# Layer 0 of a three-layer edge convolution: early gathers of source rows, places looked up by one-hot products, and destination rows in pairs

**Profiler page.** How to read it: one execution, slowest core, us unless ns; L and a number is a source line. 1 busy time by engine, 2 the same in 40 slices (tenths; PEclk the granted TensorE clock), 3 DMA queues, 4 the chain that set the end, 5 groups by cost and what they waited for, 6 DMA issues and landing times.

```text
span 2128.6 us, 38152 instructions
## 1 busy us (share of the span) xinstructions
PE 1444.8 (68%) x6587; PEld 743.6 (35%) x6587; DVE 1279.3 (60%) x3305; ACT 1265.4 (59%) x2823; POOL 1567.2 (74%) x1662
## 2 busy tenths in 40 slices
PE   6850888766666667688988888688888888800000
PEld 2320444333333333344444444344444444400000
DVE  7980665333333333566666666466666666668877
ACT  7960555444444444455555555466666666678888
POOL 7777777777777776677777777577777777667776
PEclk9985999889888888899999999899999999955555
DMA  7859997323232222344344344255555555545555
GB/s 165 173 137 303 264 274 187 66 63 65 60 64 62 62 62 57 72 80 78 79 81 78 79 81 78 57 102 107 106 104 107 106 103 107 102 127 156 157 152 138
DMA packets 498184, 239.60 MB, mean 113 GB/s; under 512 B 346219, under 2 KB 467824, under 8 KB 498152
## 3 DMA queue, kind: packets, MB, share of 16 engines
q0 software_dynamic: 52704, 64.96, 18.1%
q1 hardware_dynamic: 284096, 88.07, 17.1%
q10 hardware_dynamic: 161352, 86.23, 15.1%
HBM read 142.62 MB, written 95.54 MB: 112 GB/s over the span
## 4 chain that ended last, share of the span: by engine, by line
POOL 47%; issue 26%; DMA 16%; PE 5%; DVE 3%; ACTq 1%; ACT 1%; POOLq 1%; SPq 0%; DVEq 0%
POOL rows L593 39%; DMA rows<-edge_rows,idx 7%; POOL paired_rows L616 4%; POOL rows L640 3%; DMA idx<-start_of 3%; PE hidden_ps L781 2%; DMA rows<-x_in,idx 2%; DMA xi_rows<-rows 1%; DMA idx<-dst_row 1%; PE feat_ps L720 1%; DMA rows<-node_table,idx 1%; PE value_ps L748 1%; DVE arena L1184 1%; ACTq L895 1%; DVE arena L1204 1%
## 5 line engine op out<-in xcount | busy, mean ns | idle before, releaser
L593 POOL DMA_INDIRECT rows<-edge_rows,idx x784 | 740.5, 945 | 269.3 <-issue 226.5
L781 PE MATMUL hidden_ps<-arena,w_sb 128*128 128x512 f32 x1176 | 604.9, 638 | 35.0 <-ACT arena L861 26.1
L593 POOL DMA_INDIRECT rows<-node_table,idx x392 | 369.9, 944 | 119.5 <-issue 117.6
L870 ACT ACTIVATE arena<-value_ps,b_sb 64x256 f32<-64x256 f32 x588 | 275.5, 468 | 303.3 <-PE value_ps L748 294.8
L887 ACT ACTIVATE arena<-hidden_ps,b_sb 128x512 f32<-128x512 f32 x588 | 394.2, 685 | 88.4 <-PE hidden_ps L781 73.3
L720 PE MATMUL feat_ps<-ident,rows 128*128 128x128 f32 x1176 | 201.9, 297 | 328.2 <-DMA rows<-edge_rows,idx 123.5
L861 ACT ACTIVATE arena<-feat_ps 64x512 f32<-64x512 f32 (+1 forms) x294 | 174.1, 592 | 373.9 <-PE feat_ps L720 305.4
L748 PE MATMUL value_ps<-arena,w_sb 128*64 128x256 f32 (+1 forms) x2352 | 348.6, 421 | 0.9 <-ACT arena L887 0.8
L1106 DVE TENSOR_TENSOR_SCAN arena<-arena,feat_ps 64x512 f32<-64x512 f32 (+1 forms) x196 | 250.1, 1276 | 152.8 <-PE feat_ps L720 150.0
L1136 DVE TENSOR_TENSOR_SCAN arena<-mask_ps,arena 65x512 f32<-65x512 f32 x196 | 250.2, 1276 | 144.7 <-ACT arena L870 141.7
L720 PEld LDWEIGHTS feat_ps<-ident,rows 128*128 128x128 f32 x1176 | 134.3, 147 | 558.8 <-issue 283.3
(11 more groups left out here) (113 smaller groups left out, 1216.2 us busy)
## 6 DMA issues: line engine op xcount, KB each, us to landing
edge_rows<-made_all ACTq DMA_DIRECT2D x392, 128.0 KB
rows<-edge_rows SPq DMA_DIRECT2D x196, 128.0 KB
rows<-edge_rows,idx POOLq DMA_INDIRECT x980
node_table<-arena ACTq DMA_DIRECT2D x7, 1848.0 KB, 20.6
arena<-x_in ACTq DMA_DIRECT2D x7, 1792.0 KB, 11.7
early<-x_in SPq DMA_DIRECT2D x28, 448.0 KB
next_rows<-early SPq DMA_DIRECT2D x28, 448.0 KB
rows<-x_in SPq DMA_DIRECT2D x98, 128.0 KB
```

The source lines that it names most:

```text
L593: pool.indirect_dma_start(out=places[:, t, :], out_offset=None, in_=table, in_offset=bass.IndirectOffsetOnAxis(ap=idx[k][:, t:t + 1], axis ...
L781: pe.matmul(hidden_ps[:, h, 0:span(l, n)], w1_sb[:, l, h * P:(h + 1) * P], feat[b][:, 0:span(l, n)], start=True, stop=True).then_inc(hidde ...
L870: last = act.activation(value[b][0:D, e * G // 2:e * G // 2 + c], value_ps[e * D:(e + 1) * D, 0:c], ACT.Identity, bias=b2_sb[e * D:(e + 1) ...
```

**Starting point.**

- time of the profiled execution: 2130.38 us
- its span: 2128.6 us
- PE busy: 1444.8 us (68%)
- VectorE busy: 1279.3 us (60%)
- ScalarE busy: 1265.4 us (59%)
- GpSimd busy: 1567.2 us (74%), 1662 instructions
- chain that ended last: POOL 47%, issue 26%, DMA 16%, PE 5%, DVE 3%
- far-row gathers from the node table: 392, mean 944 ns
- gathers from the edge rows, layers 1 and 2: 784, mean 945 ns
- gathers of destination rows from `x`: 144, mean 973 ns
- gathers of pairs in layer 0: 124, mean 944 ns

**Computes.**

```python
def _edge_conv(x, src, dst, w1, bb1, w2, bb2):
    xi = x[dst]
    xj = x[src]
    m = jnp.concatenate([xi, xj - xi], axis=-1)          # 128 wide
    h = jax.nn.relu(m @ w1 + bb1) @ w2 + bb2             # 128 -> 256 -> 64
    agg = jax.ops.segment_sum(h, dst, num_segments=N)
    cnt = jax.ops.segment_sum(jnp.ones((dst.shape[0],), h.dtype), dst, num_segments=N)
    return agg / jnp.maximum(cnt, 1.0)[:, None]
for l in range(3):
    x_l = _edge_conv(x_l, src, dst, W1[l], b1[l], W2[l], b2[l])   # relu between layers
x = _layernorm(x + x_l, axis=-1)
```

**Change tried.** While the node table is made, the source (far) rows of the first 36 groups are gathered from `x`, in jobs of four gathers with three buffers, and stored in a new table `xj_rows`. The far rows of the other 62 groups are gathered from the node table in jobs too, 27 of them ahead of layer 0 and 35 during it (three jobs in each eight groups). In layer 0 every group loads its far rows from `xj_rows` and gathers its destination rows as pairs. So `copied` and `chosen` now stand in all 98 groups of layer 0. The ring that writes `next_rows` runs ahead of layer 0, from ScalarE's queue, and its VectorE work is interleaved with the look-up from its thirteenth group on. The place that the node table gave to the rows of the first 36 groups is found instead by one-hot products on TensorE (16 small matmuls for a group), with the selection on VectorE. The node table has one place per row, not two; the second goes with the rows of `edge_rows[0]`.

```diff
-W = D + 2
+W = D + 1
+JOB_SLOTS = 3
+ROUND = 2 * SLOTS
 EARLY = 36
+BEFORE = 63
+LOOK_FIRST = 12
...
-            over_groups(pool, gather_destinations, count=EARLY)
+            over_groups(pool, gather_sources, size=JOB_SLOTS, count=EARLY)
             pool.wait_ge(after_made, 1)
...
-            for l in range(L):
+            pool.wait_ge(node_stored, 16 * PIECES)
+            with pool.Fori(EARLY // JOB_SLOTS, BEFORE // JOB_SLOTS) as i:
+                for j in range(JOB_SLOTS):
+                    gather_job(i * JOB_SLOTS + j, i, j)
+            for j in range(SLOTS):
+                pool.wait_ge(ahead_stored[j], 16 * sum(1 for c in range(NEXT_CHUNKS) if c % SLOTS == j))
+            over_groups(pool, gather_round, size=ROUND, peel=2)
+            for l in range(1, L):
                 gather_layer(l)
             gather_pairs(edge_rows[2])
...
+            def gather_round(i, k):
+                n, s, use = i * ROUND + k, k % SLOTS, i * (ROUND // SLOTS) + k // SLOTS
+                jobs = BEFORE // JOB_SLOTS + i
+                if not isinstance(n, int) or n < NG // ROUND * ROUND:
+                    for j, at in enumerate((0, 3, 6)):
+                        if k == at:
+                            gather_job(jobs * JOB_SLOTS + j, jobs, j)
+                wait_alone(pool, pair_idx_loaded[s], 16 * (use + 1))
+                for a in range(T // 2):
+                    pool.indirect_dma_start(
+                        out=paired_rows[s][:, 2 * a:2 * a + 2, :].rearrange("p a d -> p (a d)"), out_offset=None, in_=row_and_next,
+                        in_offset=bass.IndirectOffsetOnAxis(ap=pair_idx[s][:, 2 * a:2 * a + 1], axis=0))\
+                        .then_inc(paired[s], 16)
...
+            def look(i, k):
+                g = i * SLOTS + k
+                if isinstance(g, int) and g == 0:
+                    for b in range(2):
+                        spread(b, b)
+                pe.wait_ge(hot_made, 2 * (g + 1))
+                for t in range(T):
+                    if not isinstance(g, int) or g > 0:
+                        wait_alone(pe, looked, (g - 1) * T + t + 1)
+                    for a in range(2):
+                        for h in range(2):
+                            last = pe.matmul(look_ps[t], look_hot[k % 2][:, a, t:G:T], look_bytes[:, h, a * HALF:(a + 1) * HALF],
+                                             start=a == 0 and h == 0, stop=a == 1 and h == 1)
+                    last.then_inc(row_found, 1)
...
-                        pe.wait_ge(gathered[k], 16 * T * (gathers_before(l, k) + i + 1))
-                        if late:
-                            pe.wait_ge(chosen, n - EARLY + 1)
+                        if l == 0:
+                            pe.wait_ge(far_loaded[k], 16 * (i + 1))
+                            pe.wait_ge(chosen, n + 1)
                         else:
-                            pe.wait_ge(near_loaded[k], 16 * (nears_before(l, k) + i + 1))
+                            pe.wait_ge(gathered[k], 16 * T * (gathers_before(l, k) + i + 1))
+                            pe.wait_ge(near_loaded[k], 16 * (gathers_before(l, k) + i + 1))
...
-                    if l == 0 and exists(n + 1) and (late or (isinstance(n, int) and n == EARLY - 1)):
-                        s_next, use = (k + 1) % SLOTS, i + (k + 1) // SLOTS - early_uses()
+                    if l == 0 and exists(n + 1):
+                        s_next, use = (k + 1) % SLOTS, i + (k + 1) // SLOTS
                         act.wait_ge(paired[s_next], 16 * (T // 2) * (use + 1))
                         act.activation(near_half(0, s_next), paired_rows[s_next][:, :, :], ACT.Copy).then_inc(copied, 1)
...
+            over_groups(dve, look, count=LOOK_FIRST)
+            for k in range(SLOTS):
+                look_and_ring(LOOK_FIRST // SLOTS, k)
+            with dve.Fori(LOOK_FIRST // SLOTS + 1, EARLY // SLOTS) as i:
+                for k in range(SLOTS):
+                    look_and_ring(i, k)
```

More of the change, by code:

```diff
@@ L67 @@
 RUN = 7
+JOB_SLOTS = 3
+ROUND = 2 * SLOTS
 EARLY = 36
+BEFORE = 63
+HALF = PER // 2
+LOOK_FIRST = 12
 SEGS = 7
@@ L251, in program @@
         constants = sem("constants")
-        index_made = sem("index_made")
+        job_idx_loaded = sems("job_idx_loaded", JOB_SLOTS)
+        job_gathered = sems("job_gathered", JOB_SLOTS)
+        job_stored = sems("job_stored", JOB_SLOTS)
+        job_cleared = sem("job_cleared")
+        src_line_in = sem("src_line_in")
+        bytes_step = sem("bytes_step")
+        start_step = sem("start_step")
+        last_turned = sem("last_turned")
+        carry_turned = sem("carry_turned")
+        starts_turned = sem("starts_turned")
+        start_made = sem("start_made")
+        hi_step = sem("hi_step")
+        lo_step = sem("lo_step")
+        hi_spread = sem("hi_spread")
+        hot_made = sem("hot_made")
+        row_found = sem("row_found")
+        looked = sem("looked")
+        ends_looked = sem("ends_looked")
+        starts_kept = sem("starts_kept")
         parts_cut = sem("parts_cut")
@@ L357, in over_groups, with shifted @@
                 step(n // size, n % size)
[L359 to L377, removed]
         def gathers_before(l, k):
-            return early_uses() + l * uses(k)
-        def nears_before(l, k):
-            return early_uses() + (l - 1) * uses(k) if l else 0
+            return (l - 1) * uses(k)
+        def shifted(part):
+            return slice(part.start + 1, part.stop + 1)
         def near_half(l, k):
-            return rows[k][:, :, xi_part(l)]
+            return rows[k][:, :, shifted(xi_part(l))]
         def far_half(l, k):
-            return rows[k][:, :, D:D + W] if l == 0 else rows[k][:, :, xj_part(l)]
+            if l == 0:
+                return rows[k][:, :, 1 + D:1 + D + W]
+            return rows[k][:, :, 0:W] if l == 1 else rows[k][:, :, shifted(xj_part(l))]
         def wait_alone(eng, semaphore, value):
@@ L443, in _ @@
             sp.dma_start(dst_i[:, :], dst).then_inc(dst_in, 16)
+            for j in range(JOB_SLOTS):
+                sp.dma_start(job_idx[j][:, :], src[:, j * T:(j + 1) * T]).then_inc(job_idx_loaded[j], 16)
             for a, ap in enumerate((dst_line, dst_line_back)):
                 sp.dma_start(line[:, a, :], bass.AP(ap.tensor, 0, [[G, NG], [1, G + 1]])).then_inc(line_in, 16)
-            sp.wait_ge(index_made, 1)
             sp.wait_ge(edges_in, 48)
             sp.wait_ge(same_prev_made, 2)
[L453 to L480, removed]
@@ L482, in _, with finish_job @@
-            sp.wait_ge(has_made, 4)
-            for k in range(SLOTS - 1):
-                load_ahead(k, k)
-            for l in range(L):
-                near = by_group(xi_rows if l == 0 else edge_rows[l - 1])
+            sp.wait_ge(job_cleared, JOB_SLOTS)
+            def finish_job(m, i, j):
+                if isinstance(m, int) and m >= NG:
+                    return
+                wait_alone(sp, job_gathered[j], 16 * T * (i + 1))
+                if not isinstance(m, int) or m + JOB_SLOTS < NG:
+                    sp.dma_start(job_idx[j][:, :], src_i[:, cols(m + JOB_SLOTS)]).then_inc(job_idx_loaded[j], 16)
+                sp.dma_start(by_group(xj_rows)[bass.ds(m, 1), :, :].rearrange("a p n -> p (a n)"),
+                             job_rows[j][:, :, :].rearrange("p t w -> p (t w)")).then_inc(job_stored[j], 16)
@@ new lines, in load_far @@
+            def load_far(n, k):
+                sp.dma_start(pair_idx[k][:, :], dst_word[:, cols(n)]).then_inc(pair_idx_loaded[k], 16)
+                sp.dma_start(far_half(0, k), by_group(xj_rows)[bass.ds(n, 1), :, :].rearrange("a p (t w) -> p (a t) w", t=T))\
+                    .then_inc(far_loaded[k], 16)
+            with sp.Fori(0, EARLY // JOB_SLOTS) as i:
+                for j in range(JOB_SLOTS):
+                    finish_job(i * JOB_SLOTS + j, i, j)
+            for j in range(JOB_SLOTS):
+                sp.wait_ge(job_stored[j], 16 * -(-(SLOTS - j) // JOB_SLOTS))
@@ new lines, in _, with load_round @@
+            for k in range(SLOTS):
+                load_far(k, k)
+            with sp.Fori(EARLY // JOB_SLOTS, BEFORE // JOB_SLOTS) as i:
+                for j in range(JOB_SLOTS):
+                    finish_job(i * JOB_SLOTS + j, i, j)
+            def load_round(i, k):
+                n = i * ROUND + k
+                jobs = BEFORE // JOB_SLOTS + i
+                if k == 0 and (not isinstance(n, int) or n < NG // ROUND * ROUND):
+                    for j in range(JOB_SLOTS):
+                        wait_alone(sp, job_stored[j], 16 * jobs)
+                if isinstance(n, int) and n >= NG // ROUND * ROUND:
+                    sp.wait_ge(job_stored[k], 16 * jobs)
+                if not isinstance(n, int) or n >= SLOTS:
+                    wait_alone(sp, turned, n - SLOTS + 1)
+                    wait_alone(sp, places_kept, n - SLOTS + 1)
+                    load_far(n, k % SLOTS)
```

(186 more changed lines are left out.)

217 lines of the change are left out of this document (123 added, 94 removed).

**Forecast.** The prediction took layer 0's pair loop, no longer GpSimd's gathers, as the bound: 365 + 5 + 611 + 14 gives 995 us instead of 859, so 2131 + 136, about 2267 us; predicted 2265 us, 8 in 10 between 2225 and 2320.

**Effect.** The edit cost 8.6% of the run time.

The kernel got slower: 2314.1 us (median of 4 runs, 2313.56 to 2319.47) against 2131.37 us, a ratio of 1.0864 with a 95% interval of 1.0845 to 1.0882. That is 183 us more, inside the predicted range of 2225 to 2320 us and 49 us above the predicted 2265 us.

A forecast was written before the change was run, and what follows sets the result against it.

The forecast's parts named there:

- 72 fewer gathers: Whole kernel: 144 destination gathers dropped, 72 pair gathers added; 90 us less on GpSimd, but the pair loop would bind instead.
- layer 0 would start at about 365 us: Ahead of layer 0: 27 gather jobs until 334 us, ring stores ending near 365 us, instead of a start at 199 us.
- 97 groups at 6.3 us, 611 us: Layer 0, first turn to last: the loop turn, products, evacuation, copy, choice takes 6.3 us a group, 611 us in all.
- The rest: After layer 0's last turn: about 14 us to layer 1's gathers; layers 1, 2 and the norm keep their pace.
- The way to faster: Layer 0: pair loop overlaps, groups go at GpSimd's 4.3 us, layer 0 ends near 800 us, kernel about 2075 us; faster 0.06.

**Why the prediction was right, and the term that was too small.**

**The main cause.** The change gives all 98 groups of layer 0 their destination rows as pairs and takes gathers off GpSimd there, and layer 0 then ran at the pace of a loop through three engines. ScalarE copied the pair rows of the next group only behind the hidden products of this one, VectorE chose after that, and TensorE turned the rows last. The groups took 6.86 us each in the mean, where GpSimd's gathers would have allowed 4.4 us. With the copy moved ahead of the hidden products and the choice ahead of the scan, and nothing else touched, the kernel took 2077.9 us instead of 2314.1: the loop cost 236 us, more than the 183 us that the change lost. Without it the change wins 2.4%, although layer 0 still begins 168 us later: its first choice came at 371.8 us in the changed kernel and at 370.2 us with both moves.

**That 72 fewer gathers would not help: right.** The prediction said that GpSimd would have 336 gathers during layer 0, 4.3 us a group, but that the loop from one group's turn over products, evacuation, copy and choice to the next turn, 6.3 us, would hold it back. The trace after has 332 such gathers, and shows GpSimd waiting 251.8 us for pair indices, and in layer 0 each group's turn waits for the choice. With the copy and the choice moved early in the kernel before, the time was 0.9997 of its own (0.9987 to 1.0006): its six gathers, 7.5 us a group, hid the loop. A page of the Trainium skill, "Perfetto Trace Analysis", advises in "Optimization Strategies", where TensorE is idle waiting for other engines, to optimize the ones that block the critical path. This case agrees: TensorE was idle for 203.3 of 665 us, and one copy of 0.41 us, moved earlier in ScalarE's order, was worth 148 us.

**That layer 0 would start at about 365 us: right in time, by luck.** The first pair gather came at 366.8 us. The prediction had 27 jobs of four gathers done by 334 us and the ring of 28 chunks, through at 365 us, as what layer 0 waits for. It was the other way round: the ring's last store is issued at 340.7 us, and GpSimd's jobs end at 366 us. The ring began at 225.0 us, near the estimated 220, and needed 116 us to that store, where 145 had been estimated. The jobs started 24 us later than assumed, as GpSimd waited 28.2 us for stores in the early stretch where it had waited 3.4 us, and took 143.8 us and not 135, since the diff puts 28 jobs ahead of the first pair gather. Two errors met.

**97 groups at 6.3 us, 611 us: the term that was too small.** Measured were 665.0 us from first choice to last, 6.86 us a group, so 54 us more. That is all of the 49 us between 2265 and 2314.1 and a little over; every other stretch came within 3 us of its term. The loop itself was right: at full clock one group took 6.31 us. But every group has 2.1 us of idle TensorE time, and after it the granted clock fell in about one group of three, which then took 7.7 to 7.8 us (0.54 of full clock over 3.67 us of such a group, and 1.00 for the rest). The prediction priced all groups by one at full clock and put the clock at nothing without a reason, and the trace of the kernel before already spoke against it. There the granted clock of this stage, the last number but two, was 0.84:

```profile
410.00:842.00 432.00, 296.95 (x1216) 155.11 (x1217) 156.20 (x461) 184.82 (x345) 326.56 (x347) 0.84 0.29 63
```

And of its 61 steps from choice to choice, 28 took 6.3 to 6.4 us but 18 took 7.7 to 7.8 us; only the mean, 7.5 us, was that of the gathers. With the copy moved in the changed kernel, TensorE's idle time fell from 203 to 106 us in that stretch, the granted clock rose from 0.90 to 1.00, and the matmuls, as many as before, took 407.3 us instead of 461.7, a difference of 54.4 us. "TensorE: Matmul & The Clock Gate" of the Trainium skill says in "Part 1: The HAM clock gate" that "the default state is throttled, and activity releases the throttle". The trace agrees in the direction: more idle time went with a lower granted clock. By that rule the term would have come out above 611 us; how far above, the busy times show.

**The rest: right.** From the last choice to layer 1's first gather the trace has 12.2 us against the predicted 14 from the last turn, and from there to the end 1268.7 us against 1269.7 before. Two stretches add up to the loss of the profiled execution, 190 us up to layer 1: 168.0 us of later start and 22.1 us of a longer layer 0.

**The way to faster** was that the loop might overlap, for a time near 2075 us. It did not overlap in the changed kernel; with the copy and the choice moved early it could, and then layer 1 began at 806.6 us, against the predicted 800, and the time was 2077.9 us. The price of that rival was right, and its condition was not met.

**What to carry to other kernels.**

When work is taken from the engine that bounds a stage, look for the longest loop from one iteration to the next among the other engines, and set its length against the new pace: here 6.3 us stood behind 7.5 us of gathers and became the bound when they fell to 4.4 us. Here the loop was a matter of where in an engine's program order an instruction stood whose inputs were ready early, and in the kernel before, where the loop was hidden, moving it cost nothing. Price a loop that leaves TensorE idle by the mean of many groups and look at the granted clock: one group at full clock gave 6.3 us where the mean was 6.86.

**What the runs showed of the hardware.**

The granted clock went with small gaps. With 2.10 us of idle time before each turn, in a loop of 6.31 us at full clock, it was 0.90, and one group in three took 7.7 to 7.8 us: after the same gap its first 3.67 us ran at 0.54. With about 1.1 us of idle time in 5.3 us the clock was 1.00 over 513 us. So shortening the loop by 0.9 us gave 1.5 us a group.

GpSimd's gathers kept their pace at every DMA load seen here: 0.945 us and 0.30 us to the next one, while the DMA share was 0.36, 0.58 and 0.85. What slowed GpSimd in the early stretch was mainly the wait for a buffer's store, 28.2 us, not the gathers.
